# Last pair of heads of an attention kernel: output jobs ordered by halves of queries, operand splits redistributed over the tiles

## Chip, cores and metric

One Trainium2 chip, 8 cores. Each core computes one of the 8 images by itself; nothing is exchanged. The time is that of the slowest core, in microseconds, median of the runs.

## The reference

```python
def _L0_conv_ref(x, rope, qkv_w, qkv_b, proj_w, proj_b):
    B, H, W, C = x.shape                       # (8, 32, 32, 768)
    N = H * W                                  # 1024
    nh, hd = (NUM_HEADS, HEAD_DIM)             # 12, 64
    qkv = jnp.einsum('bnc,cd->bnd', x.reshape(B, N, C), qkv_w) + qkv_b
    qkv = qkv.reshape(B, N, 3, nh, hd).transpose(2, 0, 3, 1, 4)
    q, k, v = (qkv[0], qkv[1], qkv[2])
    q = _apply_rope_cat(q, rope)
    k = _apply_rope_cat(k, rope)
    attn = jnp.einsum('bhqd,bhkd->bhqk', q * SCALE, k)
    attn = jax.nn.softmax(attn, axis=-1)
    out = jnp.einsum('bhqk,bhkd->bhqd', attn, v)
    out = out.transpose(0, 2, 1, 3).reshape(B, H, W, C)
    return jnp.einsum('bhwc,cd->bhwd', out, proj_w) + proj_b

x = x + _L0_conv_ref(_gn(x), ...)              # _gn: group norm, 32 groups
```

All of it is float32.

## The kernel before

Every matmul operand is split into a high part, rounded to the type that TensorE takes at full rate, and a low part, the rest. A product of two split operands is three matmuls (high by high, high by low, low by high). Channels lie on the partitions; the 12 heads are worked in 6 pairs (p = 0 to 5, `LAST` = 5).

A pair is 32 tiles. A tile is 128 keys by 512 queries of one head: tiles 0 to 7 are head 0 with the first half of the queries, 8 to 15 head 0 with the second, 16 to 23 and 24 to 31 the same for head 1. Eight tiles are a unit. The order is written out by hand in tables keyed by the tile, and every engine walks through the same tiles:

- TensorE in tile i: `scores` of tile i+2 (2 matmuls into one of three `st` banks), the row maxima or the column sums that `Y_PLAN` has (into two `by` banks), `values` of tile i (2 matmuls, into `u1` and `u2`; a third in the last unit), and in the pairs before the last the projections of the next pair (into the bank `bx`). In the last pair `bx` takes the output jobs instead. In tiles 0, 8, 16 and 24 the output products stand ahead of `values`, in the others behind.
- ScalarE in tile i: in the first tile of a unit `unit_out` (two copies out of `u1`, `u2`), then the two exponentials of tile i+2 (`p_hi`, and `st` in place), rows, `split_sum`, and in the last pair the roundings of weights and attention.
- VectorE in tile i: `unit_sum` (first tile of a unit), maxima, `p_lo` of tile i+2, reciprocals, in the last pair `att_low` and the evacuation of an output job.
- GpSimd: `split_sum` (`sum_lo`) at the second tile of a unit; `add_up` at odd tiles 1, 3 and 5 of a unit (two adds of `p_hi` tiles into `acc`, at the third one also `acc_sum`), low parts of weights, normalisations at tiles 22 and 31. In the last pair the adds of the last unit are left to TensorE.
- SyncE issues all DMAs in one hand-written order.

The end of the kernel is the output projection: out = wp · att + x + bias. It contracts over 6 row tiles t of attention (one per pair). For the first four (`OUT_PAIRS` = 4) it is done within the last pair, as 12 jobs (6 output row tiles c by 2 halves of queries); a job is 12 matmuls into `bx`, six in one tile and six in the next, and is then evacuated by VectorE (`out_part`: add bias and residual x into `res[c]`). The rest, t = 4 and 5, is the tail behind tile 31, into eight banks (`TAIL`, `tail_early`, `tail_late`).

What a product needs: the weight row tile t (`wp`, 768 wide) is loaded into one of four places, rounded by ScalarE into `xn_hi` (line 765) and its rest taken by GpSimd into `xn_lo` (line 576); both by `WP_SPLIT`, which is keyed by tile. Attention row tile t is rounded by ScalarE (`split_att`, line 686) and its rest taken by VectorE (`att_low`, line 861), in two halves of 512 queries, by `ATT_SPLIT`. Their places are pieces of buffers that are no longer used. `GIVE_WAY` makes GpSimd wait, ahead of its adds, for a number of `att_low`.

Residuals x are loaded into `res[c]`, which are the buffers `sin2`, `cos2`, `raw["v"]`, `raw["q"]`, `raw["k"]`, `rot` in this order. `w_raw`, `rot`, `sin2`, `cos2` are at first the places of the weights.

## Time and profile before

| | |
|---|---|
| time, median of 3 runs | 525.33 us (525.23 to 526.61) |
| profiled execution | 525.46 us |
| its slowest core (0), span | 523.7 us |
| spans of the eight cores | 521.3 to 523.7 us |
| TensorE matmul, busy on core 0 | 475.9 us (91%) |
| VectorE | 415.4 us (79%) |
| ScalarE | 348.9 us (67%) |
| GpSimd | 361.4 us (69%) |
| first tile of the last pair | about 415 us |
| first matmul of the tail | 503.35 us |
| last matmul | 519.91 us |

In the rows PE is TensorE's matmuls, DVE VectorE, ACT ScalarE, POOL GpSimd, SPq SyncE's DMA queue. A row of the timeline has start and duration in us, engine, line, operation, out<-in, sizes, count, and in brackets the idle time before it and what ended it. Names are those of the buffers, so an output product reads, for instance, `bx<-w_hi,xn_hi` (a piece of `w_hi` holds attention). Durations of matmuls include their pipeline; their starts stand closer together.

### The profile page before, as it was taken

The numbers are of one execution on the slowest core, as the hardware profiler recorded it, in microseconds if no ns is written. First come the engines' busy times: TensorE is split into PE (matmuls) and PEld (weight loads), VectorE is DVE, ScalarE is ACT, GpSimd is POOL, SyncE is SP. The second block draws the span as 40 slices with busy tenths as digits, with TensorE's granted clock in tenths as the row PEclk, the third lists the DMA queues.
The fourth block names the chain that finished last, engine by engine and source line by source line (L and its number), as shares of the span: only waits on it lengthen the run. The fifth ranks groups of instructions, "written<-read, shape, count | busy, mean of one in ns | idle before, by whom it ended". The sixth has DMA issues, their size and how long they took to land.

```text
span 523.7 us, 7024 instructions; the slowest of 8 cores (521.3 to 523.7 us)
## 1 busy us (share of the span) xinstructions
PE 475.9 (91%) x2086; PEld 368.4 (70%) x2086; DVE 415.4 (79%) x625; ACT 348.9 (67%) x606; POOL 361.4 (69%) x271
## 2 busy tenths in 40 slices
PE   0399999998999999999899999999999866999997
PEld 0288578665787777887678877778877644878785
DVE  4666478998887978879787889897798799674765
ACT  0341368878787688868777787878778885554630
POOL 5100038997759898878998599996989997635610
PEclk9999999999999999999999999999999999999999
DMA  8725820331621433413506224252245456100006
GB/s 196 216 55 133 191 75 31 74 69 41 152 68 33 121 82 79 100 45 92 121 22 152 72 70 104 60 122 80 55 88 123 127 134 201 62 1 1 21 12 240
DMA packets 24229, 48.72 MB, mean 93 GB/s; under 512 B 9344, under 2 KB 9344, under 8 KB 24192
## 3 DMA queue, kind: packets, MB, share of 16 engines
q1 hardware_dynamic: 24192, 48.28, 36.1%
q8 instruction: 17, 0.28, 0.2%
q14 instruction: 20, 0.16, 0.1%
HBM read 19.80 MB, written 3.19 MB: 44 GB/s over the span
## 4 chain that ended last, share of the span: by engine, by line
PE 64%; DVE 13%; issue 8%; ACT 8%; DMA 3%; POOL 2%; SPq 1%; ACTq 0%; DVEq 0%; POOLq 0%
PE bx L1001 15%; PE bx L1019 7%; PE by L1106 6%; PE u L1082 6%; PE st L1063 6%; PE st L1064 5%; PE u L1076 5%; PE st L1001 4%; DVE maxes L830 4%; DVE p_lo L809 3%; DMA att<-xT 2%; ACT st L617 2%; DVE raw_k L815 2%; PE st L1019 2%; PE by L1112 2%
## 5 line engine op out<-in xcount | busy, mean ns | idle before, releaser
L616 ACT ACTIVATE p_hi<-st 128x512 fp32r<-128x512 f32 x192 | 115.0, 599 | 78.9 <-PE st L1064 77.4
L809 DVE TENSOR_TENSOR p_lo<-st,p_hi 128x512 fp32r<-128x512 f32 x192 | 130.5, 683 | 22.1 <-ACT st L617 21.3
L830 DVE TENSOR_REDUCE maxes<-by 128x1 f32<-128x512 f32 x192 | 124.6, 682 | 23.8 <-PE by L1106 23.6
L530 POOL TENSOR_TENSOR acc<-acc,p_hi 128x512 f32<-128x512 f32 x92 | 127.1, 1403 | 20.2 <-ACT p_hi L616 14.9
L617 ACT ACTIVATE st<-st 128x512 f32<-128x512 f32 x192 | 114.4, 596 | 0.0
L525 POOL TENSOR_TENSOR acc<-p_hi 128x512 f32<-128x512 f32 x46 | 63.0, 1391 | 50.4 <-ACT p_hi L616 49.1
L1082 PE MATMUL u<-p_lo,vs 128*128 128x512 f32 x192 | 77.6, 404 | 6.3 <-DVE p_lo L809 4.7
L1076 PE MATMUL u<-p_hi,vs 128*128 128x512 f32 x192 | 77.2, 402 | 1.5 <-issue 1.4
L1063 PE MATMUL st<-qa,ka 128*128 128x512 f32 x192 | 75.8, 395 | 2.7 <-ACT qb L654 2.7
L1064 PE MATMUL st<-qb,kb 128*128 128x512 f32 x192 | 75.3, 392 | 0.0
L1106 PE MATMUL by<-ka,qa 128*128 128x512 f32 x184 | 64.7, 404 | 6.5 <-DVE maxes L830 5.9
L1001 PE MATMUL bx<-xn_hi,w_hi 128*128 128x512 f32 x174 | 68.5, 394 | 0.2 <-DVE w_lo L798 0.2
L1001 PE MATMUL bx<-xn_lo,w_hi 128*128 128x512 f32 x174 | 68.3, 392 | 0.0
L1001 PE MATMUL bx<-xn_hi,w_lo 128*128 128x512 f32 x174 | 68.2, 392 | 0.0
L1082 PEld LDWEIGHTS u<-p_lo,vs 128*128 128x128 f32 x192 | 36.3, 189 | 20.0 <-DVE p_lo L809 9.5
L1106 PEld LDWEIGHTS by<-ka,qa 128*128 128x128 f32 x184 | 34.5, 187 | 22.0 <-DVE maxes L830 14.5
L543 POOL TENSOR_TENSOR sum_lo<-acc_sum,sum_hi 128x512 fp32r<-128x512 f32 x23 | 30.7, 1333 | 21.3 <-ACT sum_hi L682 21.0
L1063 PEld LDWEIGHTS st<-qa,ka 128*128 128x128 f32 x192 | 36.1, 188 | 11.9 <-issue 4.9
L1076 PEld LDWEIGHTS u<-p_hi,vs 128*128 128x128 f32 x192 | 36.1, 188 | 9.6 <-issue 3.5
L1064 PEld LDWEIGHTS st<-qb,kb 128*128 128x128 f32 x192 | 36.1, 188 | 8.0
L1001 PEld LDWEIGHTS bx<-xn_hi,w_hi 128*128 128x128 f32 x174 | 32.7, 188 | 8.5 <-ACT raw_k L630 0.7
L1001 PEld LDWEIGHTS bx<-xn_hi,w_lo 128*128 128x128 f32 x174 | 32.7, 188 | 7.2
(211 smaller groups left out, 797.7 us busy)
## 6 DMA issues: line engine op xcount, KB each, us to landing
w_raw<-wqkv SPq DMA_DIRECT2D x16, 384.0 KB, 3.3
ka<-k_hi SPq DMA_DIRECT2D x24, 256.0 KB, 4.6
att<-xT SPq DMA_DIRECT2D x6, 512.0 KB, 10.5
rot<-raw_q SPq DMA_DIRECT2D x48, 64.0 KB, 2.0
qa<-q_hi SPq DMA_DIRECT2D x12, 256.0 KB, 3.0
qb<-q_hi SPq DMA_DIRECT2D x12, 256.0 KB, 3.7
qa<-raw_q SPq DMA_DIRECT2D x12, 256.0 KB, 4.3
kb<-raw_k SPq DMA_DIRECT2D x12, 256.0 KB, 4.4
```

The costliest lines, as they stand in the source:

```text
L525: m = g.tensor_tensor(acc[:, j], p_hi[:, j], p_hi[:, 2 + j], ALU.add)
L530: m = g.tensor_tensor(acc[:, j], acc[:, j], p_hi[:, 2 * r + j], ALU.add)
L616: a.activation(p_hi[:, k], st[:, n % ST], ACT.Exp, scale=SCALE).then_inc(hi_done, 1)
L617: a.activation(st[:, n % ST], st[:, n % ST], ACT.Exp, scale=SCALE).then_inc(exp_done, 1)
L809: v.tensor_tensor(p_lo[:, n % (KT // 2)], st[:, n % ST], p_hi[:, i % KT], ALU.subtract).then_inc(lo_done, 1)
L830: v.tensor_reduce(maxes[:, i // 2, i % 2:i % 2 + 1], by[:, bank], AX.X, ALU.max, negate=True).then_inc(y_free[bank], 1)
L1001: return t_.matmul(bank, wt[:, t * P:t * P + P], xt[:, t * N + half * Q:t * N + half * Q + Q], start=i == 0, stop=i == PROD - 1)
L1063: t_.matmul(st[:, n % ST], ka[h][:, key], qa[h][:, qs], start=True, stop=False)
L1064: t_.matmul(st[:, n % ST], kb[h][:, key], qb[h][:, qs], start=False, stop=True).then_inc(st_done, 1)
L1076: t_.matmul(u1[:], vs[h][:, k, 0:2 * D], p_hi[:, k], start=k == 0, stop=k == KT - 1)
L1082: t_.matmul(u2[:], vs[h][:, k, D:3 * D], p_lo[:, n % (KT // 2)], start=k == 0, stop=k == KT - 1).then_inc(pv_done, 1)
L1106: m = t_.matmul(by[:, bank], queries[:, qt * P:qt * P + P], keys[:, kh * Q:kh * Q + Q], start=True, stop=True)
```

## The change

Output jobs run over the six row tiles with the first half of the queries and then with the second (before: both halves of each row tile in turn), and start at tile 7 (before 6), so that they are evacuated in even tiles 8 to 30 (before odd tiles 7 to 29). Attention is split half by half: the first halves of t = 0 to 3 are rounded in tiles 3 to 6 and their rests taken in 4 to 7, the second halves in 9, 11, 13, 15 and 10, 12, 14, 16 (before: both halves at once in tiles 1, 3, 4, 6). Weights are split one by one in tiles 0, 1, 3, 5, 9, 11 (before two each in 0, 2, 8). GpSimd gives way at other tiles. Residual buffers are taken in the order `raw["v"]`, `raw["q"]`, `raw["k"]`, `sin2`, `cos2`, `rot`, and five of the six are loaded ahead of the column copies of the previous pair's last sum. The count of every kind of arithmetic instruction stays as it is.

```diff
--- before.py
+++ after.py
@@ -84,9 +84,9 @@
 
 
 OUT_PAIRS = LAST - 1
-OUT_JOBS = [(n // HALVES, n % HALVES, 0, OUT_PAIRS) for n in range(CT * HALVES)]
-
-OUT_FIRST, OUT_PRODUCTS = 6, 3 * OUT_PAIRS
+OUT_JOBS = [(n % CT, n // CT, 0, OUT_PAIRS) for n in range(CT * HALVES)]
+
+OUT_FIRST, OUT_PRODUCTS = 7, 3 * OUT_PAIRS
 OUT_PLAN = {i: [] for i in range(TILES)}
 for _n, _job in enumerate(OUT_JOBS):
     OUT_PLAN[OUT_FIRST + 2 * _n].append((_job, 0, OUT_PRODUCTS // 2))
@@ -95,12 +95,17 @@
 
 TAIL = [(c, half, OUT_PAIRS, PAIRS) for half in range(HALVES) for c in range(CT)]
 
-GIVE_WAY = {1: 1, 3: 2, 5: 3, 7: 4}
-
-WP_SPLIT = {0: (0, 1), 2: (2, 3), 8: (4, 5)}
+WP_SPLIT = {0: 0, 1: 1, 3: 2, 5: 3, 9: 4, 11: 5}
 
 ATT_LATE = TILES // 2 + 10
-ATT_SPLIT = {1: (0,), 3: (1,), 4: (2,), 6: (3,), ATT_LATE: (LAST - 1,)}
+ATT_HIGH = {3: (0, 0), 4: (1, 0), 5: (2, 0), 6: (3, 0), 9: (0, 1), 11: (1, 1), 13: (2, 1), 15: (3, 1)}
+ATT_LOW = {4: (0, 0), 5: (1, 0), 6: (2, 0), 7: (3, 0), 10: (0, 1), 12: (1, 1), 14: (2, 1), 16: (3, 1)}
+GIVE_WAY = {5: 1, 7: 3, 9: 4, 11: 5, 13: 6, 15: 7, 17: 8}
+
+
+def att_at(t, half):
+
+    return half * OUT_PAIRS + t if t < OUT_PAIRS else HALVES * t + half
 
 
 def mx(head, half, i, nxt=0):
@@ -242,7 +247,7 @@
         w0_raw = {"q": w_raw[:], "k": recip_b[:, 0:C], "v": acc[:].rearrange("p a q -> p (a q)")[:, 0:C]}
         w0_v_hi, w0_v_lo = p_flat[:, 0:C], p_flat[:, C:2 * C]
         wp_raw = [w_raw[:], rot[:, 0:C], sin2[:, 0:C], cos2[:, 0:C]]
-        res = [sin2[:], cos2[:], raw["v"][:], raw["q"][:], raw["k"][:], rot[:]]
+        res = [raw["v"][:], raw["q"][:], raw["k"][:], sin2[:], cos2[:], rot[:]]
         pieces = [whole[:, base + n * Q:base + n * Q + Q]
                   for whole, base, count in ((xn_hi, CT * C, 3), (xn_lo, CT * C, 3), (w_hi, 0, 3), (w_lo, 0, 3),
                                              (hi["q"], 0, 2), (hi["k"], 0, 2)) for n in range(count)]
@@ -421,31 +426,28 @@
                         load_w("k", e)
                     load_w("v", e)
                 else:
+                    sp.wait_ge(x_done, X_AT["tr", LAST, 1] + 1)
+                    sp.dma_start(res[0], res_v[0]).then_inc(res_load[0], 16)
                     for t in range(len(wp_raw), CT):
                         sp.wait_ge(wplo_done, t - len(wp_raw) + 1)
                         sp.dma_start(wp_raw[t % len(wp_raw)], wp_v[t]).then_inc(wp_load[t % len(wp_raw)], 16)
-
-                    sp.wait_ge(wplo_done, len(wp_raw))
-                    for c in range(2):
+                    for h in range(2):
+                        sp.wait_ge(set_load[h]["q"], PAIRS * SET["q"])
+                        sp.wait_ge(kb_load[h], PAIRS * 16)
+                    for c in range(1, 5):
+                        if c > 2:
+                            sp.wait_ge(wplo_done, c)
                         sp.dma_start(res[c], res_v[c]).then_inc(res_load[c], 16)
                 if p:
                     sums_to_columns(p * UNITS - 1)
                 if nxt:
                     for half in range(HALVES):
                         rotate(e, "q", half)
-                else:
-                    for c in range(2, CT):
-                        if c == 2:
-                            sp.wait_ge(x_done, X_AT["tr", LAST, 1] + 1)
-                        elif c == 3:
-                            for h in range(2):
-                                sp.wait_ge(set_load[h]["q"], PAIRS * SET["q"])
-                                sp.wait_ge(kb_load[h], PAIRS * 16)
-                        elif c == 5:
-                            sp.wait_ge(wplo_done, CT)
-                        sp.dma_start(res[c], res_v[c]).then_inc(res_load[c], 16)
                 if p:
                     spread_reciprocals(p * UNITS - 1)
+                if not nxt:
+                    sp.wait_ge(wplo_done, CT)
+                    sp.dma_start(res[5], res_v[5]).then_inc(res_load[5], 16)
                 if nxt and e + 1 < PAIRS:
                     load_w("q", e + 1)
                 if nxt:
@@ -567,11 +569,11 @@
                         split_sum(p * UNITS + i // KT - 1)
                     if p == LAST and i in GIVE_WAY:
 
-                        pool.wait_ge(attlo_done, 2 * GIVE_WAY[i])
+                        pool.wait_ge(attlo_done, GIVE_WAY[i])
                     if i % 2 and i + 1 < TILES and p * UNITS + (i + 1) // KT < LAST_UNIT:
                         add_up(p, i + 1)
                     if p == LAST:
-                        for t in WP_SPLIT.get(i, ()):
+                        for t in [WP_SPLIT[i]] if i in WP_SPLIT else []:
                             pool.wait_ge(wphi_done, t + 1)
                             g.tensor_tensor(xn_lo[:, t * C:t * C + C], wp_raw[t % len(wp_raw)], xn_hi[:, t * C:t * C + C],
                                             ALU.subtract).then_inc(wplo_done, 1)
@@ -681,9 +683,8 @@
                     act.wait_ge(y_done[bank], n_before + 1)
                 a.copy(sum_hi[:], acc_sum[:]).then_inc(sumhi_done, 1)
 
-            def split_att(t, halves=range(HALVES)):
-                for half in halves:
-                    a.copy(att_hi(t, half), att[:, t, half * Q:half * Q + Q]).then_inc(atthi_done, 1)
+            def split_att(t, half):
+                a.copy(att_hi(t, half), att[:, t, half * Q:half * Q + Q]).then_inc(atthi_done, 1)
 
             def round_x(t):
                 a.activation(xn_hi[:, t * N:t * N + N], att[:, t, :], ACT.Identity, bias=neg_mean[:]).then_inc(xhi_done, 1)
@@ -760,16 +761,20 @@
                         if i == 0:
 
                             act.wait_ge(x_done, X_AT["v", LAST, 1] + 1)
-                        for t in WP_SPLIT.get(i, ()):
+                        for t in [WP_SPLIT[i]] if i in WP_SPLIT else []:
                             act.wait_ge(wp_load[t % len(wp_raw)], 16 * (t // len(wp_raw)) + 16)
                             a.copy(xn_hi[:, t * C:t * C + C], wp_raw[t % len(wp_raw)]).then_inc(wphi_done, 1)
                         if i == ATT_LATE:
 
                             act.wait_ge(st_done, LAST * TILES + TILES // 2)
-                        for t in ATT_SPLIT.get(i, ()):
+                            act.wait_ge(att_done, 2 * LAST)
+                            split_att(LAST - 1, 0)
+                            split_att(LAST - 1, 1)
+                        if i in ATT_HIGH:
+                            t, half = ATT_HIGH[i]
 
                             act.wait_ge(att_done, 2 * t + 2)
-                            split_att(t)
+                            split_att(t, half)
             act.wait_ge(pv_done, PAIRS * TILES)
             act.wait_ge(u_free, LAST_UNIT)
             a.copy(t1(LAST_UNIT)[0:D, :], u1[D:P, :]).then_inc(t1_done, 1)
@@ -778,9 +783,9 @@
             for part, cut in quarters:
                 a.copy(last_low[part, :], u2[D:P, cut]).then_inc(lastlow_done, 1)
             act.wait_ge(att_done, 2 * LAST + 2)
-            split_att(LAST, [0])
+            split_att(LAST, 0)
             act.wait_ge(lastatt_done, 2)
-            split_att(LAST, [1])
+            split_att(LAST, 1)
 
         @block.vector
         def _(dve):
@@ -855,11 +860,10 @@
                     dve.wait_ge(rd_store, n * 16)
                 v.reciprocal(cols_inv[rows, :], col_sums[rows, :]).then_inc(recip_done, 1)
 
-            def att_low(t, halves=range(HALVES)):
-                for half in halves:
-                    dve.wait_ge(atthi_done, 2 * t + half + 1)
-                    v.tensor_tensor(att_lo(t, half), att[:, t, half * Q:half * Q + Q], att_hi(t, half),
-                                    ALU.subtract).then_inc(attlo_done, 1)
+            def att_low(t, half):
+                dve.wait_ge(atthi_done, att_at(t, half) + 1)
+                v.tensor_tensor(att_lo(t, half), att[:, t, half * Q:half * Q + Q], att_hi(t, half),
+                                ALU.subtract).then_inc(attlo_done, 1)
 
             def out_part(job):
                 c, half, _, _ = job
@@ -948,13 +952,16 @@
                     if i in RECIPROCALS and p * UNITS + RECIPROCALS[i] > 0:
                         reciprocals(p * UNITS + RECIPROCALS[i])
                     if p == LAST:
-                        for t in ATT_SPLIT.get(i, ()):
-                            if t == 2:
+                        if i in ATT_LOW:
+                            if ATT_LOW[i] == (2, 0):
 
                                 for h in range(2):
                                     for o in "qk":
                                         dve.wait_ge(set_load[h][o], PAIRS * SET[o])
-                            att_low(t)
+                            att_low(*ATT_LOW[i])
+                        if i == ATT_LATE:
+                            att_low(LAST - 1, 0)
+                            att_low(LAST - 1, 1)
                         for job, _, end in OUT_PLAN[i]:
                             if end == 3 * (job[3] - job[2]):
                                 out_part(job)
@@ -978,7 +985,7 @@
             for part, cut in quarters:
                 v.tensor_tensor(att[D:P, LAST, Q + cut.start:Q + cut.stop], last_num[part, :], last_recip[part, :],
                                 ALU.mult).then_inc(lastatt_done, 1)
-            att_low(LAST, [1])
+            att_low(LAST, 1)
             for half in range(HALVES):
                 for c in range(CT):
                     n = half * CT + c
@@ -1027,7 +1034,7 @@
                     if i % 3 == 0:
 
                         pe.wait_ge(wplo_done, job[2] + i // 3 + 1)
-                        pe.wait_ge(attlo_done, 2 * (job[2] + i // 3) + job[1] + 1)
+                        pe.wait_ge(attlo_done, att_at(job[2] + i // 3, job[1]) + 1)
                     m = out_product(i, bx[:], job)
                 if last == 3 * (job[3] - job[2]):
                     m.then_inc(x_done, 1)
```

## Rows read from the trace of the kernel before

**Rows 1.** the page's head (core 0, the slowest).
```profile
span 523.7 us, 7024 instructions; the slowest of 8 cores (521.3 to 523.7 us)
```

**Rows 2.** three stretches of core 0: stretch, length, busy time by engine, clock, DMA.
```profile
430.00:440.00 10.00, 6.84 (x28) 4.49 (x27) 10.00 (x10) 7.33 (x14) 8.67 (x6) 1.00 0.50 159
...
440.00:450.00 10.00, 8.17 (x36) 6.28 (x35) 9.14 (x14) 5.26 (x9) 6.88 (x6) 1.00 0.44 157
...
450.00:460.00 10.00, 10.00 (x47) 8.12 (x46) 6.13 (x13) 4.80 (x9) 6.38 (x6) 1.00 0.10 29
```

**Rows 3.** waits of TensorE behind 400 us: total, times, longest.
```profile
PE by L1106 <- DVE maxes L830: 4.8, 3, 2.4
...
PE bx L1019 <- DVE sin L869: 1.8, 1, 1.8
```

**Rows 4.** timeline of TensorE: start, duration, instruction, idle before it.
```profile
443.10 0.50 PE L1019 MATMUL bx<-xn_hi 128*128 128x512 f32 x1 [1.83 <-DVE sin L869]
...
444.60 0.40 PE L1076 MATMUL u<-p_hi,vs 128*128 128x512 f32 x1
...
464.06 0.39 PE L1019 MATMUL bx<-w_hi,xn_lo 128*128 128x512 f32 x1
...
464.29 0.40 PE L1063 MATMUL st<-qa,ka 128*128 128x512 f32 x1
...
465.30 0.50 PE L1019 MATMUL bx<-xn_hi 128*128 128x512 f32 x1 [0.38 <-DVE raw_v L869]
```

**Rows 5.** timeline of VectorE.
```profile
421.02 1.28 DVE L830 TENSOR_REDUCE maxes<-by 128x1 f32<-128x512 f32 x2
...
422.82 2.13 DVE L861 TENSOR_TENSOR w_hi<-att,xn_hi 128x512 fp32r<-128x512 f32 x1
...
460.74 0.69 DVE L809 TENSOR_TENSOR p_lo<-st,p_hi 128x512 fp32r<-128x512 f32 x1 [0.20 <-ACT st L617]
...
464.49 0.75 DVE L869 SCALAR_TENSOR_TENSOR raw_v<-bx,bias_p,raw_v 128x512 f32<-128x512 f32 x1 [0.19 <-PE bx L1019]
...
493.70 2.38 DVE L861 TENSOR_TENSOR ka<-att,qa 128x512 fp32r<-128x512 f32 x2
```

**Rows 6.** timeline of GpSimd.
```profile
419.53 1.82 POOL L576 TENSOR_TENSOR xn_lo<-w_raw,xn_hi 128x768 fp32r<-128x768 f32 x1
...
423.12 1.28 POOL L543 TENSOR_TENSOR sum_lo<-acc_sum,sum_hi 128x512 fp32r<-128x512 f32 x1
...
425.63 2.52 POOL L525 TENSOR_TENSOR acc<-p_hi 128x512 f32<-128x512 f32 x2 [1.23 <-DVE w_lo L861]
...
459.91 1.29 POOL L538 TENSOR_TENSOR acc_sum<-acc 128x512 f32<-128x512 f32 x1
...
493.69 3.55 POOL L554 TENSOR_TENSOR att<-att,recip_b 64x512 f32<-64x512 f32 x2 [1.21 <-DMA recip_b<-reciprocals]
```

**Rows 7.** timeline of ScalarE.
```profile
418.48 0.84 ACT L765 CAST xn_hi<-w_raw 128x768 fp32r<-128x768 f32 x1
...
421.45 1.15 ACT L686 CAST xn_hi<-att 128x512 fp32r<-128x512 f32 x2
...
459.62 0.60 ACT L616 ACTIVATE p_hi<-st 128x512 fp32r<-128x512 f32 x1 [1.32 <-PE st L1064]
```

**Rows 8.** timeline of SyncE's queue.
```profile
434.08 1.14 SPq L378 DMA_DIRECT2D cols<-t  x2
```

**Rows 9.** core 6 span; stretches of cores 1 and 6; TensorE, core 6.
```profile
core 6: 521.6 us, clock 0.993
...
430.00:432.00 2.00, 2.00 (x6) 1.58 (x5) 2.00 (x3) 0.95 (x3) 1.37 (x3) 0.50 0.44 115
...
442.00:444.00 2.00, 2.00 (x6) 1.55 (x5) 0.58 (x1) 1.01 (x2) 0.91 (x1) 0.50 0.12 16
...
439.34 0.50 PE L1019 MATMUL bx<-xn_hi 128*128 128x512 f32 x1 [1.83 <-DVE sin L869]
```

## Prediction

> **What bounds the kernel now.** The page first: the span [rows 1] is 523.7 us inside a profiled execution of 525.46 us, so 1.8 us lie around it; the sum is made against 525.46, which stands 0.13 us above the median of the runs, 525.33. Then the stretches of the last pair on core 0 [rows 2]: TensorE is busy 6.8 and 8.2 us of ten before 450 and all of the ten behind it. So there are two stages. Up to about 443 us VectorE, ScalarE and GpSimd set the pace and TensorE waits. From there to the last product TensorE sets it, and any microsecond that it waits is lost. The waits by name [rows 3] say the same: 4.8 us for the row maxima and 1.8 us at the output bank early on, and behind them only 0.38 us at tile 16 ([rows 4], at 465.30) and as much at tile 24, where output products stand ahead of the value products. The work of TensorE is the same in both kernels, so the result is the change in its waits. I compare at one mark: `values` of tile 8 begins at 444.60 [rows 4], with three groups of six output products behind it (tiles 6, 7 and 8).
>
> **The first stage, tiles 0 to 8.** The change halves the residual splits there (four on each of ScalarE and VectorE for eight), takes two of six weight splits out, and starts the output jobs one tile later.
>
> The unit costs, from start to start where instructions stand back to back. ScalarE: a weight rounding holds it 0.72, a residual rounding 0.52, both exponentials 1.02 [rows 7]. VectorE: 0.60 for a maximum or a `p_lo`, 0.70 for an evacuation [rows 5]. GpSimd: 1.79 for a weight's low part, 1.25 for `sum_lo`, 2.5 for a pair of adds, 1.3 for `acc_sum` [rows 6]. A VectorE subtraction of two SBUF tensors (`att_low`) needs 0.6 alone, but the one of 422.82 took 2.13, until `sum_lo` on GpSimd had ended at 424.40; the GpSimd instruction after such a one is late by about 0.5. So the two engines take turns at these, instruction by instruction.
>
> VectorE goes on as before to 422.82 and then does not stop for two subtractions (2.66 us, to 425.48): the maxima of tile 2 start there at once, `neg_m` ends 2.6 us earlier, at 426.0. From there ScalarE has a heavier tile than VectorE, 2.2 to 2.35 us (exponentials 1.02, a weight or a row copy 0.6 to 0.72, a residual 0.52). On paper those of tile 5 run 423.82 to 424.84, the third weight to 425.56, a residual to 426.08; going on so, the exponentials of tiles 6 to 9 come at 426.1, 428.3, 430.5 and 432.8, against 435.8 for tile 9 before. TensorE, fed by these and by the first three `att_low` (until 434.1), would be through with the first nine of job 0's products at about 434.9.
>
> Then the new wait. Products 9 to 11 need the fourth weight's low part, which GpSimd now makes last in tile 5. Its queue has no gap from 419.53 [rows 6]: four weights 7.2, `sum_lo` 1.25, three pairs of adds 7.5, `acc_sum` 1.3 and semaphores 0.2 make 17.4, to 436.9, and four turns given to `att_low` at 0.5 make 438.9. TensorE waits some 4 us for it, the longest wait of the stage. Six products end by the mark at 438.95 + 0.70 = 439.65, with twelve done. Counting the missing six at 1.40 (0.23 apart, [rows 4]), it stands at 441.05 against 444.60: **gain 3.55 us**. Bounds: the four turns may cost GpSimd nothing or 0.6 each, which gives 5.5 to 3.1.
>
> SyncE's queue: the column copies of the previous pair's last sum [rows 8] now stand behind the residual loads, the last of which waits for that same weight (438.9, not 434.08). Their reader is the reciprocal of tile 11 (about 450), so 4.9 us of delay are covered by 9. The first residual load moves ahead of the weight reload, which has until tile 9. The spreads are issued before all of it as now. No cost.
>
> **The second stage, tiles 9 to 31.** Here the change moves work in. The evacuation goes from odd to even tiles, four `att_low` stand in the even tiles 10, 12, 14, 16 ahead of it on VectorE, and the two of tile 26 now also share their tile with it. What queues behind: evacuation, next group of products on the one bank, all of TensorE.
> Measured from a tile's first product (S): exponentials start at S+0.66, `p_lo` at S+1.78 and ends at S+2.38 [rows 4, 5, 7]. A free evacuation needs 1.24 us from the last product to the next on the bank (464.06 to 465.30, [rows 4]).
> - Tiles 16 to 24: the old waits (0.38 at tiles 16 and 24, 0.08 at 18 and 22) go, because products of one job no longer need the bank inside it: -0.92. In return tiles 17 and 21 give 0.15.
> - Tile 10: tile 8 ends at 440.1 (`values` 0.46), tile 9 at 442.9 (12 matmuls), so `att_low` comes due at 442.9 + 2.38 = 445.3, inside the second add of a pair (444.95 to 446.2; `sum_lo` follows the exponentials of tile 11 and `sum_hi`, to 442.3, and ends 443.65). It ends 446.8, evacuation 447.5, products at 447.55 instead of 446.83: +0.72.
> - Tile 12: from the end of that `att_low` the next is due in 4.58 (0.75 + 0.05 + 1.40 + 0.66 + 1.12 + 0.60). GpSimd needs 4.4 for a weight (1.79), a semaphore and a pair of adds (2.5), so the sixth weight has begun 0.2 before and holds it 1.8: products 0.9 late. If it gets in first, 0. I take +0.9.
> - Tiles 14 and 16: GpSimd has finished its adds and waits for the next unit; the 0.6 of an `att_low` fits into the two maxima's matmuls of tiles 15 and 17. 0.
> - Tile 26: the two `att_low` took 2.38 at 493.70, beside the normalisation that started at 493.69 [rows 5, 6]. Both shift alike (reciprocal to normalisation 4.82; TensorE less its 0.38 wait), so they meet again. The evacuation starts at S+2.39+2.4 = 4.8 and frees the bank at 5.55; TensorE has work until 4.15: +1.4. Without the meeting 0.2; with GpSimd first 2.6.
> - The end: the last evacuation is one tile later, with three matmuls over it (0.92 of the 1.24): +0.3. The other chain to the end, from the sum of tile 27 over its column copies to the last normalisation, gains 1.40 us of cover by the same move.
> Together -0.92 + 0.15 + 0.72 + 0.9 + 1.4 + 0.3 = **+2.55**. Its bounds: all collisions missed, -0.3; all at their worst (1.4, 1.6, 2.6), +5.1.
>
> **The clock.** Core 0 was granted 1.00 throughout, core 1 only 0.50 at 430 to 432, and so for 6 us in all behind its own 2.5 us wait for the maxima [rows 9]; cores 2, 4, 5 and 7 show the like, all in the stage where TensorE is not the bound, and none of them is the slowest. Core 6 shows what half clock costs when TensorE is the bound: it resumed at 439.34, 3.76 ahead of core 0's 443.10, fell to 0.50 in 442 to 444, and ended 2.1 ahead (521.6 against 523.7): 1.66 lost. The changed kernel makes a wait of 4 us just ahead of the saturated stage. I expect core 0, too, to fall to 1.2 GHz there. Price: 1.66, of which some 0.7 is spent where TensorE would wait at tile 11 anyway: +1.0. Bounds 0 and 2.4 (a fall as long as core 1's, 6 us at half clock with 4.9 of it behind the restart). The Trainium skill, "TensorE: Matmul & The Clock Gate", section "HAM oscillation — how this bites in real kernels", warns that a kernel whose matmuls wait long enough is slowed to the lower clock when they resume; by that rule this term is paid on every core, and the rows of cores 1 and 6 agree.
>
> **The sum.** 525.46 - 3.55 + 2.55 + 1.0 = 525.46; set against the median it is **525.3 us**. A difference of 0.3% (1.6 us) is what a measurement of this kernel can tell from none.
>
> **The rivals.**
> (a) Likeliest, 0.45: the early gain is given back at tiles 10, 12, 26 and by the clock; 523.9 to 526.8, at 525.3.
> (b) The collisions miss, 0.27: VectorE gets in before the sixth weight and the normalisation. For it: margins are 0.2 and 0.01 us, and core to core stages differ by more. Then 525.3 - 0.9 - 1.2 = 523.2, and 522.2 if the clock doesn't fall either. Against: before, the two subtractions of tile 26 did meet.
> (c) Slower, 0.22: the long wait at tile 8 takes the clock down for the longer time, at the start of the stage that TensorE bounds: 2.4 in place of 1.0, and the groups still collide: 526.7; with the order at tile 26 turned (2.6 in place of 1.4) 527.9. It decides if more than 3 us behind the restart run at 0.50. Against: core 6 was back in about 3 us.
> (d) The fourth weight isn't what TensorE waits for, 0.06: if GpSimd loses nothing to the turns, the wait ends at 436.9 and the gain is 5.5: 523.3.
>
> Range: 522.6 to 527.3 leaves out the ends of (b), (c). Faster by over 0.3%: most of (b), half of (d), and a little of (a): 0.30. Slower: (c) and the upper end of (a): 0.23. Within: 0.47.
>
> **What would show it.** In the trace of the changed kernel: a TensorE wait near 4 us at `bx` in tile 8 ended by GpSimd's `xn_lo`, and the three tiles before it at ScalarE's pace; `values` of tile 8 about 5 us earlier than now; waits for the evacuation of 0.7, 0.9 and 1.4 us at tiles 11, 13, 27; `att_low` of 0.7 us in tiles 14 and 16 and of 1.5 to 2.5 in tiles 10 and 12; a granted clock of 0.5 for about 3 us from 439 on in most cores. I am wrong if GpSimd has gaps before the fourth weight, if the subtractions run at 0.7 throughout, or if the clock stays at 1.00 on the slowest core.

## The result and the profile after

The changed kernel took 524.45 us (median of 20 runs, 523.64 to 525.90) against 525.46 us of the kernel before on the same chip (20 runs). The ratio is 0.9982, with a 95% interval of 0.9974 to 0.9990: a gain of about 0.95 us, real but within the 0.3% that the prediction counts as no change. A second measurement gave 0.9983 (0.9967 to 0.9999).

The page's head, against [rows 1]; the slowest is now core 6:

```profile
span 522.5 us, 7025 instructions; the slowest of 8 cores (518.9 to 522.5 us)
```

Core 6 in the same three stretches as [rows 2]:

```profile
430.00:440.00 10.00, 7.04 (x24) 4.50 (x23) 9.89 (x14) 6.62 (x12) 6.38 (x4) 0.90 0.48 145
440.00:450.00 10.00, 9.94 (x42) 7.79 (x42) 7.57 (x14) 6.96 (x13) 7.91 (x6) 0.93 0.01 2
450.00:460.00 10.00, 9.47 (x41) 7.34 (x41) 8.07 (x11) 5.94 (x11) 6.30 (x5) 1.00 0.26 80
```

TensorE is saturated from 440 on (core 0 before: from about 443 on), but has lost half a microsecond of 450 to 460, where core 0 had lost none. Core 4, which kept its full clock from 423 on, shows the waits best. TensorE's waits behind 414 us, to set beside [rows 3]:

```profile
PE bx L1026 <- POOL xn_lo L578: 2.4, 1, 2.4
...
PE by L1113 <- DVE maxes L835: 2.3, 2, 1.2
...
PE bx L1026 <- DVE sin L873: 1.2, 1, 1.2
```

(One of the two waits for the maxima, 1.16 us in tile 0, was there before; the other, 1.12 us, stands in tile 7.) In TensorE's timeline, as [rows 4]: the fourth weight at tile 8, `values` of tile 8, and the three late evacuations:

```profile
437.06 0.50 PE L1026 MATMUL bx<-w_hi,xn_hi 128*128 128x512 f32 x1 [2.43 <-POOL xn_lo L578]
...
437.86 0.39 PE L1083 MATMUL u<-p_hi,vs 128*128 128x512 f32 x1
...
445.81 0.50 PE L1026 MATMUL bx<-xn_hi 128*128 128x512 f32 x1 [0.66 <-DVE raw_q L873]
...
452.37 0.50 PE L1026 MATMUL bx<-xn_hi 128*128 128x512 f32 x1 [0.52 <-DVE raw_k L873]
...
490.58 0.50 PE L1026 MATMUL bx<-xn_hi 128*128 128x512 f32 x1 [1.16 <-DVE sin L873]
```

VectorE and GpSimd of the same core, as [rows 5, 6]:

```profile
427.16 2.77 DVE L865 TENSOR_TENSOR w_hi<-att,xn_hi 128x512 fp32r<-128x512 f32 x1
...
434.67 0.67 DVE L865 TENSOR_TENSOR k_hi<-att,w_hi 128x512 fp32r<-128x512 f32 x1
...
443.48 1.61 DVE L865 TENSOR_TENSOR w_lo<-att,xn_hi 128x512 fp32r<-128x512 f32 x1
...
449.70 1.95 DVE L865 TENSOR_TENSOR w_lo<-att,xn_lo 128x512 fp32r<-128x512 f32 x1
...
456.27 0.68 DVE L865 TENSOR_TENSOR q_hi<-att,xn_lo 128x512 fp32r<-128x512 f32 x1
...
487.49 2.38 DVE L865 TENSOR_TENSOR ka<-att,qa 128x512 fp32r<-128x512 f32 x2
```

```profile
425.01 2.55 POOL L532 TENSOR_TENSOR acc<-acc,p_hi 128x512 f32<-128x512 f32 x2
...
427.52 1.86 POOL L578 TENSOR_TENSOR xn_lo<-sin,xn_hi 128x768 fp32r<-128x768 f32 x1
...
430.00 3.00 POOL L532 TENSOR_TENSOR acc<-acc,p_hi 128x512 f32<-128x512 f32 x2 [0.63 <-DVE w_hi L865]
...
434.65 2.35 POOL L578 TENSOR_TENSOR xn_lo<-cos,xn_hi 128x768 fp32r<-128x768 f32 x1
...
449.26 1.84 POOL L578 TENSOR_TENSOR xn_lo<-rot,xn_hi 128x768 fp32r<-128x768 f32 x1
...
487.73 3.26 POOL L556 TENSOR_TENSOR att<-att,recip_b 64x512 f32<-64x512 f32 x2 [1.53 <-DMA recip_b<-reciprocals]
```

`att_low` takes 0.67 alone. At tile 10 it starts inside a pair of adds, at tile 12 it starts 0.44 behind the sixth weight, at tile 26 the pair of them starts 0.24 ahead of the normalisation; at tile 14 it is free.

The granted clock just behind the restart at tile 8 differs by core. First core 4, then core 6, each at 438 to 440:

```profile
438.00:440.00 2.00, 2.00 (x11) 1.62 (x10) 1.53 (x3) 1.01 (x3) 0.00 (x0) 1.00 0.78 264
```

```profile
438.00:440.00 2.00, 2.00 (x6) 1.40 (x5) 2.00 (x4) 0.00 (x0) 0.00 (x0) 0.51 0.70 234
```

It had differed before that. In tiles 0 to 3 the clock was at 0.50 for 3 to 7 us on cores 0, 2, 3, 4 and 6 and at 1.00 on cores 1, 5 and 7. Core 4, then core 1, each at 420 to 422:

```profile
420.00:422.00 2.00, 2.00 (x6) 1.62 (x5) 1.58 (x3) 0.90 (x2) 2.00 (x3) 0.50 0.97 201
```

```profile
420.00:422.00 2.00, 1.90 (x8) 1.24 (x7) 2.00 (x5) 1.29 (x3) 2.00 (x2) 1.00 0.93 223
```

Core 1, to set beside core 4: the first `att_low`, the restart of TensorE at tile 8 and `values` of tile 8. `values` of tile 0 began at 414.49 there and at 415.38 on core 4:

```profile
425.12 3.95 DVE L865 TENSOR_TENSOR w_hi<-att,xn_hi 128x512 fp32r<-128x512 f32 x1
```

```profile
436.19 0.80 PE L1026 MATMUL bx<-w_hi,xn_hi 128*128 128x512 f32 x1 [2.43 <-POOL xn_lo L578]
...
437.64 0.63 PE L1083 MATMUL u<-p_hi,vs 128*128 128x512 f32 x1
```

So the restart is 21.7 us behind `values` of tile 0 on both, but from the restart to the mark of tile 8 are 1.45 us on core 1, at half clock, and 0.80 on core 4.

SyncE's queue of core 6, as [rows 8]; the columns are asked for behind the residual loads:

```profile
436.76 0.33 SPq L440 DMA_DIRECT2D cos<-xT  x1
437.19 1.14 SPq L383 DMA_DIRECT2D cols<-t  x2
```

**Where the time went.** Marks are the starts of `values` in tiles 0, 8, 16, 24 and 31 of the last pair, and the last matmul. All in us, mean over the eight cores of one profiled execution; the ratio is that of the timed runs, each to the kernel before on the same chip. A job group more or less (six products, 1.40) belongs to the start tile: kernels with jobs from 7 have one less in the first column than those from 6, and one more in the fourth; jobs from 8 move one more, behind tile 31.

| kernel | 0-8 | 8-16 | 16-24 | 24-31 | 31-end | sum | us | ratio (95%) |
|---|---|---|---|---|---|---|---|---|
| before (from 6) | 27.39 | 22.29 | 21.30 | 14.61 | 17.26 | 102.86 | 525.46 | 1 |
| changed (from 7) | 22.81 | 23.73 | 20.76 | 16.99 | 17.70 | 101.99 | 524.45 | 0.9982 (0.9974-0.9990) |
| changed, again | 22.90 | 23.82 | 20.76 | 17.27 | 17.70 | 102.45 | 524.56 | 0.9983 (0.9967-0.9999) |
| fourth weight at tile 4 | 22.90 | 23.25 | 20.76 | 17.01 | 17.71 | 101.63 | 524.45 | 0.9979 (0.9967-0.9991) |
| late pair at tile 27 | 22.83 | 23.88 | 20.76 | 15.95 | 17.71 | 101.13 | 523.46 | 0.9962 (0.9950-0.9975) |
| adds held | 22.92 | 22.13 | 20.77 | 16.98 | 17.68 | 100.48 | 523.58 | 0.9969 (0.9955-0.9982) |
| jobs from 6 | 25.34 | 22.54 | 21.29 | 14.55 | 17.26 | 100.98 | 523.72 | 0.9973 (0.9959-0.9987) |
| old residual order | 22.86 | 24.45 | 20.76 | 16.99 | 17.70 | 102.75 | 524.92 | 0.9997 (0.9988-1.0006) |
| before, new residual order | 27.65 | 22.25 | 21.30 | 14.57 | 17.26 | 103.02 | 525.02 | 1.0002 (0.9993-1.0010) |
| late pair and adds held | 22.85 | 22.40 | 20.75 | 15.95 | 17.70 | 99.66 | 521.54 | 0.9932 (0.9918-0.9945) |
| third weight behind `att_low` | 23.03 | 24.49 | 20.74 | 17.15 | 17.69 | 103.09 | 524.83 | 1.0000 (0.9989-1.0012) |
| held, jobs from 8 | 22.30 | 24.87 | 21.31 | 16.43 | 19.74 | 104.66 | 526.56 | 1.0017 (1.0002-1.0031) |
| held, jobs from 6 | 25.17 | 22.12 | 21.30 | 14.55 | 17.26 | 100.40 | 522.68 | 0.9947 (0.9930-0.9963) |
| held, from 8, sum first | 19.97 | 23.66 | 21.29 | 16.37 | 19.74 | 101.03 | 522.83 | 0.9963 (0.9949-0.9976) |

With the moved group counted where it was, the change gained 4.58 - 1.40 = 3.18 us up to tile 8 and gave back 79.18 - 75.46 - 1.40 = 2.32 behind it: 0.87 in all.

### The profile page after: what moved, and what is told of

Read it like the earlier page. It is cut to its first block, busy times and chain, and to the rows that moved or that the text cites. A ratio compares the mean times of both kernels' runs of the same rounds, so it can differ in the third digit from the quotient of the medians.

```text
span 522.5 us, 7025 instructions; the slowest of 8 cores (518.9 to 522.5 us)
## 1 busy us (share of the span) xinstructions
PE 479.1 (92%) x2086; PEld 371.5 (71%) x2086; DVE 413.1 (79%) x625; ACT 349.3 (67%) x606; POOL 360.8 (69%) x271
## 4 chain that ended last, share of the span: by engine, by line
PE 62%; DVE 13%; issue 8%; ACT 7%; POOL 6%; DMA 3%; SPq 1%; ACTq 0%; DVEq 0%; POOLq 0%
PE bx L1008 15%; PE by L1113 6%; PE bx L1026 6%; PE u L1089 6%; PE st L1070 6%; PE st L1071 5%; PE u L1083 5%; PE st L1008 4%; DVE maxes L835 3%; DVE p_lo L814 3%; DMA att<-xT 2%; ACT st L619 2%; POOL acc L532 2%; DVE raw_k L820 2%; PE st L1026 2%
```

## The experiments

**The fourth weight earlier.** Theory: TensorE waits at tile 8 for GpSimd's queue, so the weight alone sets the mark.

```diff
-WP_SPLIT = {0: 0, 1: 1, 3: 2, 5: 3, 9: 4, 11: 5}
+WP_SPLIT = {0: 0, 1: 1, 3: 2, 4: 3, 9: 4, 11: 5}
```

> The changed kernel with the fourth weight split in tile 4 in place of 5, so that GpSimd takes its low part ahead of the third pair of adds and acc_sum. Theory (the chain of GpSimd to the fourth weight ends the wait at tile 8): that wait, 2.4 us in the changed kernel, ends with the fourth att_low instead, about 435.3 on the clock of its core 4 and not 437.06, so 1.5 us go from the first stage and from the time, and fewer cores fall to half clock behind it. Rival (VectorE's fourth att_low is the bound; the low part of the weight only happens to end beside it): the subtraction waits for a GpSimd instruction all the same and the wait stays at 2 us or more: no change within 0.3 us.

It gained nothing up to tile 8 (22.90), and the wait at tile 8 became one for the maxima (3.8 us on core 1). Seven cores fell to half clock here too, but were back at 1.00 before the mark of tile 8, and tiles 8 to 16 took 0.5 us less than in the changed kernel. GpSimd, core 1:

```profile
427.13 2.54 POOL L532 TENSOR_TENSOR acc<-acc,p_hi 128x512 f32<-128x512 f32 x2
429.63 1.81 POOL L578 TENSOR_TENSOR xn_lo<-sin,xn_hi 128x768 fp32r<-128x768 f32 x1
431.41 1.79 POOL L578 TENSOR_TENSOR xn_lo<-cos,xn_hi 128x768 fp32r<-128x768 f32 x1
433.84 2.97 POOL L532 TENSOR_TENSOR acc<-acc,p_hi 128x512 f32<-128x512 f32 x2 [0.63 <-DVE w_hi L865]
```

VectorE, core 1:

```profile
428.06 5.71 DVE L865 TENSOR_TENSOR w_hi<-att,xn_hi 128x512 fp32r<-128x512 f32 x1
```

The first `att_low` was issued 0.36 us ahead of the end of an add, and the second add and both weights went before it. It got in when GpSimd paused to wait for it. My theory fell: whatever GpSimd has ready goes first here, so an earlier weight only makes VectorE later.

**The late attention pair one tile later.** Theory: the wait at tile 27 is the evacuation queued behind the two `att_low`.

```diff
-ATT_LATE = TILES // 2 + 10
+ATT_LATE = TILES // 2 + 11
```

> The changed kernel with the two att_low of row tile 4 in tile 27 in place of 26, away from an evacuation. Theory: the wait of 1.2 us at tile 27, which five of eight cores of the changed kernel show, goes on all of them and no other comes: -1.2 us on those cores, -0.2 on the other three, so about -1 us in the time. Rival (the wait moves on): they now hold up VectorE ahead of p_lo of tile 30 and the evacuation of tile 28, and a wait as long shows at tile 28 or 29: no change.

Confirmed. The evacuation of core 4 stands ahead of the pair, which meets no normalisation:

```profile
488.73 0.75 DVE L873 SCALAR_TENSOR_TENSOR sin<-bx,bias_p,sin 128x512 f32<-128x512 f32 x1 [0.27 <-PE bx L1026]
...
491.56 1.29 DVE L865 TENSOR_TENSOR ka<-att,qa 128x512 fp32r<-128x512 f32 x2 [0.56 <-ACT qa L687]
```

Tile 27 is 2.53 long on all eight cores, against 3.95 to 4.03 on five cores of the changed kernel and 2.87 to 2.92 on cores 0, 1 and 5, where the pair met no normalisation either (core 0's took 1.28 us). So of 1.45 us some 0.35 go to the place ahead of the evacuation and the rest to the meeting.

**The adds held back.** Theory: the waits at tiles 11 and 13 come from the order of `att_low` and GpSimd's adds and weights.

```diff
-GIVE_WAY = {5: 1, 7: 3, 9: 4, 11: 5, 13: 6, 15: 7, 17: 8}
+GIVE_WAY = {5: 1, 7: 3, 9: 5, 11: 6, 13: 7, 15: 7, 17: 8}
```

> The changed kernel with GpSimd's adds of tiles 9, 11 and 13 held until the att_low of the following even tile is done. Theory (turns between the two engines make the waits at tiles 11 and 13): the att_low of tiles 10 and 12 run in 0.7 us and the waits of 0.6 and 0.5 us go: -1.1 us. Rival (the evacuation is late for its place in the order, whoever holds the port): the waits stay above 0.3 each: -0.4 or less. A third way: the held adds are late for acc_sum and sum_lo of the unit, and TensorE waits at tile 23: slower by 0.5 or more.

GpSimd now waits ahead of its adds in tiles 9, 11 and 13 for one `att_low` more. Confirmed: 1.6 us less in tiles 8 to 16, and no wait at tiles 11 and 13. Core 4, VectorE and GpSimd:

```profile
442.92 0.68 DVE L865 TENSOR_TENSOR w_lo<-att,xn_hi 128x512 fp32r<-128x512 f32 x1
```

```profile
443.68 2.55 POOL L527 TENSOR_TENSOR acc<-p_hi 128x512 f32<-128x512 f32 x2 [2.44 <-DVE w_lo L865]
```

GpSimd idles 2.44 us there and nobody waits for it.

**Jobs from tile 6.**

```diff
-OUT_FIRST, OUT_PRODUCTS = 7, 3 * OUT_PAIRS
+OUT_FIRST, OUT_PRODUCTS = 6, 3 * OUT_PAIRS
```

> The changed kernel with the output jobs one tile earlier, from tile 6, so that evacuations fall in odd tiles as before the change and att_low stays in even ones. Theory: the waits at tiles 11, 13, 27 and the end (0.6, 0.5, 1.2, 0.24) go, the waits inside tiles 16 and 24 (0.38 each) come back, and the wait for the fourth weight falls in tile 7 with the bank's evacuation behind it, so that the first stage ends 1.5 to 2 us later against the products done: about the same time, between -0.8 and +0.8 us. Rival (parity costs nothing net in the second stage): slower by 1.5 us or more.

The last three columns are those of the kernel before, 53.10 against 55.45 less the moved 1.40: the later start cost 0.95 us in them. The first two together, 47.88, are 1.34 longer with 1.40 more work. So the order by halves is worth more with evacuations in odd tiles: the pair is 1.0 us shorter, though the interval of its ratio still meets that of the changed kernel.

**The residuals' order**, once out of the changed kernel and once alone in the kernel before (with SyncE's block of the same kernel):

```diff
-        res = [raw["v"][:], raw["q"][:], raw["k"][:], sin2[:], cos2[:], rot[:]]
+        res = [sin2[:], cos2[:], raw["v"][:], raw["q"][:], raw["k"][:], rot[:]]
```

> The changed kernel with the residuals' buffers in the old order (sin2, cos2, raw v, raw q, raw k, rot) and SyncE's old block for them; splits, jobs and tiles stay those of the changed kernel. What stood in the prediction: this part of the change costs and gives nothing, so the time stays at the changed kernel's 524.4 us. Against it: in the old order the first job's residual goes into the place of the third weight, and its load is asked for only when the fourth weight's low part is done (435.15 + 1.80 = 436.95 on core 0) and stands ahead of the column copies; the first evacuation comes 5 us later, so a load of 3 to 4 us just fits. If it doesn't, VectorE waits for the residual at tile 8, TensorE behind it for the bank, 1 to 3 us, and the column copies of the last sum shift: 525.5 to 527.5 us. I expect the second, weakly: 525.3 us, with the stage from `values` of tile 8 to tile 16 longer by about 1 us and the others the same.

> The kernel before with only the new order of the residuals' buffers and SyncE's new block. In the old kernel no evacuation waited for a residual, so if the loads matter only by their lateness, nothing changes: 525.5 us, ratio 1.000 to the kernel before, all five stages of the last pair within 0.1 us. The rival: the five loads stand ahead of the column copies and make the last sum of the pair before later, so that the reciprocals and the normalisation at tile 22 come later; then the last stages grow.

Alone it does nothing (1.0002), and the stages behind tile 8 stay within 0.04 us. Out of the changed kernel it costs little (0.9997 against 0.9982 and 0.9983). VectorE of core 0 waits for the load, asked for at 435.61:

```profile
440.57 0.75 DVE L876 SCALAR_TENSOR_TENSOR sin<-bx,bias_p,sin 128x512 f32<-128x512 f32 x1 [4.15 <-DMA sin<-xT]
```

Tile 9 takes 4.14 to 4.89 us on three cores (2.54 to 2.96 on four others, 3.55 on one, at half clock), but on those three and the one at half clock tile 13 is 2.51 to 2.53 in place of 3.34: shifted, `att_low` misses the sixth weight. In the mean of the stage tile 9 adds 0.86 and tile 8 0.38 (TensorE waits for no load there, and here all eight cores fell to half clock), tiles 11 and 13 take off 0.51: 0.7 together.

**Late pair and adds held together.**

> The changed kernel with two edits that were each measured alone: the late attention split one tile later (27 in place of 26; alone the last pair fell from 101.94 to 101.28 us) and GpSimd held back for one more subtraction at tiles 9, 11 and 13 (alone 100.74). They act in different stages, so they should add up: stage tile 8 to 16 at 22.1, tile 24 to 31 at 15.95, the pair at 99.9 (101.94 - 1.20 - 0.8 mean; on the five cores that had the wait at tile 27, -1.45 more than -1.2: 99.4). Time 522.4 us, ratio to the kernel before 0.994. If the cores were bound by the other chain, from the last sum over its column copies to the last normalisation, the gain would stop at 523.0 and a wait would appear behind tile 31.

They add up: 0.9932, 3.6 us less than before, the lowest of all (its interval still meets that of the kernel held with jobs from 6). The pair was expected at 99.9 and is 99.66, the time at 522.4 and is 521.54.

**The third weight behind the first `att_low`.** Theory: that `att_low` is passed over as long as GpSimd has work ready.

```diff
-WP_SPLIT = {0: 0, 1: 1, 3: 2, 5: 3, 9: 4, 11: 5}
+WP_SPLIT = {0: 0, 1: 1, 4: 2, 5: 3, 9: 4, 11: 5}
-GIVE_WAY = {5: 1, 7: 3, ...
+GIVE_WAY = {4: 1, 7: 3, ...
```

> The changed kernel with the third weight split in tile 4 in place of 3, and GpSimd waiting ahead of it for the first `att_low` (in place of ahead of the adds of tile 5). In the changed kernel that `att_low` (core 0: 427.63, 2.79 us) was issued 0.42 us ahead of the end of an add, and GpSimd's next instruction, the weight, went first. Theory: VectorE is passed over as long as GpSimd has its next instruction ready, and gets in at once when GpSimd pauses; then `att_low` of the first half takes 1.0 to 1.2 us here, the maxima behind it and TensorE's wait for them (1.1 to 2.0 at tile 4) shrink by about 1.7, and GpSimd loses nothing (it paused 0.63 for the same thing). The fourth weight ends at the same time, so TensorE waits that much longer at tile 8 instead: tile 0 to 8 still 22.8 us, time 524.4. Rival: the turns are strict and the late entry had another cause; then `att_low` takes 2 or more again, GpSimd idles for it, and tile 8 comes 1 us later: 525.4.

On each of cores 0 to 3 it ended 0.55 us behind the pair of adds, wherever in the pair it had been issued. Core 1, GpSimd and VectorE:

```profile
424.32 2.54 POOL L532 TENSOR_TENSOR acc<-acc,p_hi 128x512 f32<-128x512 f32 x2
427.49 1.84 POOL L578 TENSOR_TENSOR xn_lo<-sin,xn_hi 128x768 fp32r<-128x768 f32 x1 [0.63 <-DVE w_hi L865]
```

```profile
424.81 2.60 DVE L865 TENSOR_TENSOR w_hi<-att,xn_hi 128x512 fp32r<-128x512 f32 x1
```

Issued 0.79 before the end of the first add, it was passed over by the second and got in at the pause. The expected 1.0 to 1.2 us was wrong, since it was issued earlier than I had thought; the place where it got in was right. The wait for the maxima in tile 7, 1.1 to 2.0 us on most cores of the changed kernel, is 0.25 at most or gone; that at tile 8 is 3.7 on five cores (1.3 and 2.5, in two pieces, on the other three), and TensorE restarts 21.7 to 21.8 us behind `values` of tile 0 as in the changed kernel. GpSimd's queue up to the fourth weight sets that moment; what VectorE gives earlier TensorE only waits out. (Tiles 8 to 16 are 0.8 longer than in the changed kernel; here all eight cores were at half clock behind the restart, there five.)

**Jobs from tile 8, adds held**, and then with `unit_sum` ahead of the fourth `att_low`:

```diff
-OUT_FIRST, OUT_PRODUCTS = 7, 3 * OUT_PAIRS
+OUT_FIRST, OUT_PRODUCTS = 8, 3 * OUT_PAIRS
```

> The changed kernel with the jobs from tile 8 in place of 7 and GpSimd held back for one more subtraction at tiles 9, 11 and 13. Theory: the 2.4 us that TensorE waits at tile 8 for the fourth weight are empty time that a later first job turns into work, since six products (1.40 us) move from tile 7 behind tile 30 and the tenth product, the first that needs this weight, comes in tile 9. Then tile 8 is reached 1.4 + 2.4 us earlier (tile 0 to 8: 22.9 becomes 19.1 to 20.4), no half clock behind it, and the end gives back some 0.7 (last evacuation behind tile 31, 1.24 us for the bank against 0.24 now). The evacuation is in odd tiles, so the pair of subtractions in tile 26 no longer stands ahead of one. Last pair 98.3 us against 100.74 with the hold alone, time 521.2. Rival: the stage up to tile 8 is at the pace of ScalarE and of the maxima; the wait appears at other matmuls of tiles 3 to 8, and the end costs its 1 us and more: pair 100.5 or longer, time 523.5.

Missed by more than 5 us, beyond the rival too. TensorE (core 3) now waited at `values` of tile 8, for banks that `unit_sum` frees:

```profile
438.20 0.76 PE L1083 MATMUL u<-p_hi,vs 128*128 128x512 f32 x1 [3.93 <-issue]
```

Core 3, VectorE and GpSimd:

```profile
435.19 2.31 DVE L865 TENSOR_TENSOR k_hi<-att,w_hi 128x512 fp32r<-128x512 f32 x1
437.43 0.67 DVE L847 TENSOR_TENSOR t<-u,t 64x512 f32<-64x512 f32 x1
438.13 0.68 DVE L849 TENSOR_TENSOR att<-u,t 64x512 f32<-64x512 f32 x1
```

```profile
435.16 1.80 POOL L578 TENSOR_TENSOR xn_lo<-cos,xn_hi 128x768 fp32r<-128x768 f32 x1
```

The fourth weight begins 0.03 us ahead of the fourth `att_low` and holds it, and `unit_sum` is queued behind it. I had counted the weight alone as the bound of tile 8; VectorE's order is a second one, just behind it. It can be moved:

```diff
-ATT_LOW = {4: (0, 0), 5: (1, 0), 6: (2, 0), 7: (3, 0), 10: (0, 1), ...
+ATT_LOW = {4: (0, 0), 5: (1, 0), 6: (2, 0), 8: (3, 0), 10: (0, 1), ...
```

> The kernel with jobs from 8 and the hold, and one subtraction moved: `att_low` of the fourth attention tile in tile 8 behind `unit_sum` in place of tile 7 ahead of it. In the kernel with jobs from 8 all eight cores showed the same: GpSimd's fourth weight and that subtraction fall due together (core 3: 435.16 and 435.19), the weight goes first, the subtraction takes 2.31 us, `unit_sum` (0.67 and 0.68) stands behind it, and `values` of tile 8, which need the banks that it frees, wait 3.9 us until 438.20. Theory: it is this order on VectorE, not the weight, that sets tile 8 there. Then `unit_sum` starts at 435.2 and ends 436.5, `values` of tile 8 come at 436.6, tile 0 to 8 takes 20.7 us in place of 22.31, and the wait shrinks to 2.3. With a shorter wait the half clock behind it may be shorter, tile 8 to 16 22.0 to 24 in place of 24.99; the later stages stay (21.3, 16.4, 19.7). Pair 100.2 to 102.3 us, time 522 to 524.3. Rival: the wait only moves, to maxima or `p_lo` of the tiles around 8, and the pair stays at 104.7, 526.5 us.

Confirmed, with more than was expected: tiles 0 to 8 take 19.97 against 22.30 (expected 20.7), the time is 522.83 against 526.56, and the wait is 0.2 to 1.7 us (expected 2.3). On core 3 `unit_sum` runs beside the weight and TensorE waits 0.23 us (cores 1 and 4: 1.7 and 1.4), while GpSimd still makes the weight (433.33 to 435.16):

```profile
433.35 0.67 DVE L847 TENSOR_TENSOR t<-u,t 64x512 f32<-64x512 f32 x1
434.06 0.68 DVE L849 TENSOR_TENSOR att<-u,t 64x512 f32<-64x512 f32 x1
...
435.86 0.67 DVE L865 TENSOR_TENSOR k_hi<-att,w_hi 128x512 fp32r<-128x512 f32 x1
```

```profile
434.12 0.47 PE L1083 MATMUL u<-p_hi,vs 128*128 128x512 f32 x1 [0.23 <-issue]
```

Behind tile 16 this kernel still loses to the one with late pair and adds held (jobs from 7): 21.29 + 16.37 + 19.74 against 20.75 + 15.95 + 17.70 and 1.40 of work, 1.6 us.

**Jobs from 6, adds held**, and **the changed kernel again**:

> The changed kernel with the jobs from tile 6 and GpSimd held back for one more subtraction at tiles 9, 11 and 13. Alone, the jobs from 6 gave a last pair of 100.75 us (tile 8 to 16 at 22.53), the hold with jobs from 7 100.74. With jobs from 6 the evacuations stand in odd tiles and the subtractions of the second halves in even ones, so each subtraction has two tiles until the next evacuation and the hold has less to win: 100.4 us, time 523.3, against 100.74 if the theory that the hold works by keeping the sixth weight and the adds off the evacuation's path is wrong and it works by the clock alone.

> The changed kernel once more, beside the others on this chip. Measured first at 524.45 us with a ratio of 0.9982 to the kernel before; the same again if nothing but the kernel sets it. Its spread over cores goes by two things that the cores have or haven't: the half clock behind tile 8 (five of eight) and the meeting of the late subtractions with the normalisation (five of eight); if all eight should have both, the time is 0.4 us longer.

The first is as expected (100.40), with 522.68 below the 523.3 us expected. The second confirms the result. In it six cores, not five, fell to half clock behind the restart or just ahead of it, and seven had the meeting at tile 26; the mean sum is 0.46 us longer, the median time 0.1.

## Why the prediction was right, and where it was wrong

The forecast was no measurable change at 525.3 us; it came out 0.85 us lower. Rival (a), the early gain given back at tiles 10, 12, 26 and by the clock, is what happened. A tile's length, from `values` to `values` on TensorE, prices each step; the free length is that of the same tile in the kernels where nothing is late. Means are over the eight cores.

- **Tile 8's restart and mark.** TensorE was forecast to restart at 438.95 on core 0, 21.77 behind `values` of tile 0 (417.18); it did at 21.67 to 21.79 on seven cores and at 21.43 on core 2. The mark was forecast 22.47 behind; measured 22.48 to 22.65 on cores 0, 3, 4 and 6, 22.87 on core 2 and 23.11 to 23.14 on cores 1, 5 and 7. Gain 3.18, forecast 3.55. The difference is the clock's: from restart to mark cores 1, 2, 5 and 7, at half clock by then, took 1.45 us and the others 0.76 to 0.89, which is 0.33 in the mean. The prediction had the clock's price behind the mark alone.
- **GpSimd's four losses of 0.5 us.** On core 4 they came to 1.98, in another shape: a pause of 0.63 at 430.00 and three instructions late by 0.34 to 0.53. The pause, there on every core but core 2, is the gap ahead of the fourth weight that the prediction named as a sign of being wrong. It came in place of one of the four losses, so the sum held.
- **"The two engines take turns at these, instruction by instruction."** This step failed, and the rows of before spoke against it: the subtraction of 422.82 began to wait 0.30 us before `sum_lo` (423.12) started, and `sum_lo` went first [rows 5, 6]. In the changed kernel the first `att_low` took 3.92 to 3.95 us on cores 1, 5 and 7, where two further GpSimd instructions went before it, and 2.77 to 2.82 on cores 0, 3 and 4, where one did. On the former it came due 10.6 us behind `values` of tile 0, on the latter, late by their half clock in tiles 0 to 3, 11.8 behind; it ended 14.5 to 14.6 behind on both, at the same pause of GpSimd. So the second one passed delays no restart. What the failed step costs is the maxima behind the `att_low`, and that shows as the next term.
- **The wait at tile 8.** Forecast near 4 us, ended by GpSimd; measured 2.43 to 2.53 (3.66 on core 2). On cores 0 and 6 it ended with the fourth `att_low`, which the weight had held. Another 0.4 to 2.0 us stood as a wait for maxima one tile earlier (none on core 2), so the tiles before were not at ScalarE's pace, as forecast, but waited for VectorE. The restart is the same because GpSimd's chain sets it, as the kernel with the third weight behind `att_low` shows.
- **The old waits of tiles 15 to 24.** Forecast -0.92 + 0.15; tiles 15, 17, 18, 21, 22, 23 together changed by -1.18. Mis-sized by 0.4: tiles 15 and 23 lost 0.65 each, where I had read only the 0.38 that the rows call a wait, tiles 18 and 22 lost 0.18 each where I had 0.08, and tiles 17 and 21 gave back 0.47, not 0.15.
- **Tile 11, forecast +0.72.** Free 2.70; measured 2.74 to 3.64, mean 3.40: +0.70.
- **Tile 13, forecast +0.9.** Free 2.55; measured 3.29 to 3.37 on every core: +0.79. The margin of 0.2 us (measured 0.44) held on all eight, in the second profile on seven (2.52 on core 0).
- **Tile 27, forecast +1.4.** Free 2.53; +1.45 on five cores, +0.35 on cores 0, 1 and 5. Mean +1.04: a mis-sized term, since the order of 0.01 us was not the same on all cores. Moving the pair took this away.
- **The end, forecast +0.3.** 17.26 to 17.70: +0.44.
- **The clock, forecast +1.0 on every core.** Cores 1, 2, 5, 6 and 7 fell, 0, 3 and 4 did not. Up to tile 16 the five took 1.1 to 1.4 us more than cores 3 and 4. Against the kernel before, where core 6 paid too, tiles 8 and 9 are 0.58 longer in the mean, and 0.33 stand ahead of the mark: 0.91. That this is near the forecast is luck, a higher price on fewer cores. A little of it isn't the clock: core 0, at 1.00 there, took 0.6 more than core 4 for tiles 8 and 9, with VectorE late behind its held fourth `att_low`. The rule that I quoted from the Trainium skill, "TensorE: Matmul & The Clock Gate", "HAM oscillation — how this bites in real kernels", that matmuls which wait long enough come back at the lower clock, would have every core pay. The trace agrees with it on core 2, whose wait of 3.66 us was the longest; of the seven waits of 2.43 to 2.53 us four went with a fall (1, 5, 6, 7) and three did not (0, 3, 4), so it agrees only in part.
- **SyncE's queue, "no cost".** Right for the edit as made; the order itself is worth up to 0.7 us of stage 8 to 16 here, since the old one would have put a residual load in front of the first evacuation.

By terms: 0.70 + 0.79 + 1.04 + 0.44 - 1.18 + 0.58 = 2.37 (measured 2.32), against 3.55. With the 0.33 ahead of the mark counted to the clock, the first stage gained 3.51 (forecast 3.55), the clock took 0.91 (forecast 1.0) and the rest of the second stage 1.79 (forecast 2.55). So the 0.85 us come from the old waits and tile 27, 0.4 each.

## What to carry to other kernels

Where VectorE subtracts two SBUF tensors beside a busy GpSimd, make the one that has time to spare wait, or move one of them to another tile: the two edits that did it won another 0.5% (0.9932 against 0.9982), 2.6 us where the whole change had won 0.95. Look at what is queued behind such an instruction (here `unit_sum` and the evacuations) before looking at its own reader. Price a late step by the length of its tile on TensorE, since the idle time of one row hides part of it. And where cores differ, set their events against one early mark of the same core: here that showed the longer `att_low` to end at the same moment as the shorter one.
